# A recurrent cell with attention: scores also computed with the keys on partitions

**Profiler page.** How to read it: one execution, slowest core, us unless ns; L and a number is a source line. 1 busy time by engine, 2 the same in 40 slices (tenths; PEclk the granted TensorE clock), 3 DMA queues, 4 the chain that set the end, 5 groups by cost and what they waited for, 6 DMA issues and landing times.

```text
span 495.9 us, 18273 instructions; the slowest of 8 cores (491.1 to 495.9 us)
## 1 busy us (share of the span) xinstructions
PE 391.8 (79%) x7780; PEld 264.3 (53%) x7780; DVE 267.1 (54%) x1057; ACT 162.1 (33%) x598; POOL 56.8 (11%) x183
## 2 busy tenths in 40 slices
PE   3477887797888888899989988886798856557897
PEld 2365455553544554566656554444687634344575
DVE  0321656647575566667765565664264456363554
ACT  2026343322434332323332233343215243262111
POOL 1550015240111010430012002000100000000000
PEclk9985999977899997869996679996579555995789
DMA  8200343333220000000000000000000000000000
GB/s 223 75 4 1 87 117 111 111 78 96 84 75 3 3 3 3 2 3 3 3 4 1 3 3 3 1 3 2 2 0 3 1 2 0 1 3 1 1 2 11
DMA packets 3825, 14.04 MB, mean 28 GB/s; under 512 B 544, under 2 KB 672, under 8 KB 3488
## 3 DMA queue, kind: packets, MB, share of 16 engines
q1 hardware_dynamic: 3744, 12.87, 9.3%
HBM read 12.73 MB, written 0.13 MB: 26 GB/s over the span
## 4 chain that ended last, share of the span: by engine, by line
PE 49%; DVE 25%; ACT 14%; issue 8%; DMA 2%; POOL 1%; POOLq 0%; SPq 0%; DVEq 0%
PE ps L828 5%; PE ps L822 5%; PE ps L839 4%; PE ps L859 4%; ACT l_p L893 4%; DVE l_uv L873 3%; DVE l_pt L882 3%; ACT l_tt L889 3%; PE ps L304 2%; DVE l_ct L875 2%; ACT l_tc L891 2%; DVE l_tt L874 2%; DVE l_nmax L880 2%; PE ps L1098 2%; DVE l_hm L878 2%
## 5 line engine op out<-in xcount | busy, mean ns | idle before, releaser
L822 PE MATMUL ps<-l_fill 128*128 128x384 bf16 x222 | 55.8, 369 | 0.8 <-ACT ln_r L186 0.4
L839 PE MATMUL ps<-l_cq,l_hm 128*4 128x64 f32 x512 | 20.2, 234 | 24.6 <-DVE l_hm L878 24.3
L893 ACT ACTIVATE l_p<-ps,l_nmax 128x65 f32<-128x65 f32 x64 | 20.4, 318 | 53.1 <-DVE l_nmax L880 52.9
L873 DVE SCALAR_TENSOR_TENSOR l_uv<-l_tt 128x64 f32<-128x64 f32 x64 | 16.3, 255 | 35.1 <-ACT l_tt L889 35.1
L896 ACT ACTIVATE l_y<-ps,l_rcp 128x32 f32<-128x32 f32 x64 | 18.5, 289 | 39.7 <-PE ps L859 38.1
L889 ACT ACTIVATE l_tt<-ps 128x96 f32<-128x96 f32 x64 | 16.1, 252 | 45.3 <-PE ps L828 45.1
L828 PE MATMUL ps<-pack_lstm,l_attn 128*4 128x128 f32 x504 | 27.6, 294 | 3.1 <-DVE l_attn L885 1.7
L822 PEld LDWEIGHTS ps<-l_fill 128*128 128x128 bf16 x222 | 19.8, 106 | 18.7 <-issue 10.7
L844 PE MATMUL ps<-pack_lstm,l_hm 128*32 128x128 f32 x512 | 29.4, 303 | 0.0
L814 PE MATMUL ps<-pack_lstm,xn 128*4 128x128 f32 x512 | 28.8, 302 | 0.3 <-DVE xn L193 0.3
L881 DVE TENSOR_TENSOR l_ch<-l_cw,ps 128x256 f32<-128x256 f32 x64 | 26.9, 421 | 3.0 <-PE ps L844 2.8
(11 more groups left out here) (393 smaller groups left out, 863.9 us busy)
## 6 DMA issues: line engine op xcount, KB each, us to landing
pack_moe<-in_moe SPq DMA_DIRECT2D x16, 433.0 KB, 3.7
pack_lstm<-in_lstm SPq DMA_DIRECT2D x1, 1634.5 KB, 15.0
pack_attn<-in_attn SPq DMA_DIRECT2D x1, 1048.5 KB, 8.5
pack_mid<-in_mid SPq DMA_DIRECT2D x2, 485.5 KB, 3.6
pack_mid<-in_mid SPq DMA_DIRECT2D x2, 485.0 KB, 3.7
pack_first<-in_first SPq DMA_DIRECT2D x1, 448.0 KB, 3.4
pack_ffn<-in_ffn SPq DMA_DIRECT2D x1, 402.5 KB, 9.1
out_x<-pack_first SPq DMA_DIRECT2D x1, 128.0 KB, 1.7
```

Source lines behind the costliest of these rows:

```text
L822: nc.tensor.matmul(ps[:, SC, 128:128 + FILL], l_fill16[:, 0:128], l_fill16[:, 0:FILL], start=True, stop=True)
L839: mm = nc.tensor.matmul(score[32 * j:32 * j + B, 0:T], l_hm[:, cut(j, B)], l_cq[:, cut(j, T)], start=False, stop=True)
L873: nc.vector.scalar_tensor_tensor(l_uv[:, :, :], l_tt[:, 0:2, :], 1.0, l_tt[:, 2:5:2, :], ALU.add, ALU.mult).wait_op(l_tanh_ready, t + 1, G ...
L893: nc.scalar.activation(l_p[:, :], score, ACT.Exp, bias=l_nmax[:, :], accum_out=l_sum[:, :]).wait_op(l_max_ready, t + 1, GE).then_inc(l_exp ...
```

**Old kernel.**

- time, median of 3 runs: 497.1 us
- span of the profiled execution, slowest core: 495.9 us
- spans of the eight cores: 491.1 to 495.9 us
- granted TensorE clock, mean of the cores of either die: 0.844, 0.841
- busy share PE / DVE / ACT / POOL: 79% / 54% / 33% / 11%
- chain that ended last: PE / DVE / ACT / issue: 49% / 25% / 14% / 8%
- stretch 75 to 355 us: PE busy, granted clock: 233.2 of 280 us, 0.87
- from one L828 to the next on the chain, at 250.11 and 254.38 us: 4.27 us
- L873, a scalar_tensor_tensor of 128x64 on VectorE, mean: 255 ns

**Task.**

```python
g = [x_t, attn] @ W_ih.T + h @ W_hh.T + b_ih + b_hh    # 4 gates of 128
cell = sigmoid(f) * cell + sigmoid(i) * tanh(g_)
h = sigmoid(o) * tanh(cell)
scores = (c @ Wq) @ h                    # 64
p = softmax(scores)
attn = tanh(p @ c @ Wc + h @ Wh + b_out)   # Wout = [Wc, Wh]
```

**Modification.** The scores are computed twice: as before, in a row per sequence (now the 32 rows of a group all hold the same scores, with no mask), for the maximum alone; and with the keys on partitions, one column per sequence and half of the keys, in columns whose other groups hold -1e30 from the start. The exponential reads the second form and writes the operand of the context matmul directly. That operand's partner gets a column of ones, so the context matmul also gives the sum. The transpose of the probabilities, the matmul that spreads the sum, the mask matmuls and the addition of the h part before the context matmul are gone; the h part is now 32 columns wide, is copied to SBUF and added after the normalisation. VectorE transposes that result, and the tanh is applied to the transposed form, four columns wide. The matmuls of h into the next gates stand behind the context matmuls on TensorE, the h part waits for the maximum, and the filler behind the context is two matmuls instead of three.

```diff
         l_tt = sb("l_tt", [128, 5, 32])
         l_uv = sb("l_uv", [128, 2, 32])
         l_ct, l_ot = sb("l_ct", [128, 32]), sb("l_ot", [128, 32])
         l_tc = sb("l_tc", [128, B])
-        l_hm = sb("l_hm", [128, B * B])
-        l_h = l_hm[:, 0:B * B:B + 1]
-        l_nmax, l_sum, l_rcp = sb("l_nmax", [128, 1]), sb("l_sum", [128, 1]), sb("l_rcp", [128, 1])
-        l_p, l_pt = sb("l_p", [128, T + 1]), sb("l_pt", [128, T])
-        l_ch = sb("l_ch", [128, 2, D])
-        l_y = sb("l_y", [128, 32])
-        l_attn = sb("l_attn", [128, T, 32])
+        l_h = sb("l_h", [128, B])[:, :]
+        l_nmax, l_rcp = sb("l_nmax", [128, 1]), sb("l_rcp", [128, 1])
+        l_pt = sb("l_pt", [128, 2 * B])
+        l_hpart = sb("l_hpart", [128, 32])
+        l_hp_copied = sem("l_hp_copied")
+        l_y, l_yt = sb("l_y", [128, 32]), sb("l_yt", [128, 32])
+        l_attn = sb("l_attn", [128, T, B])
...
@@ -790,19 +790,23 @@
             pe.wait_ge(l_setup, L_SETUP)
             for bank in GATES:
                 nc.tensor.matmul(ps[:, bank, 0:288], l_zero16[:, 0:128], l_zero16[:, :], start=True, stop=True)
-            nc.tensor.matmul(ps[:, SC, L_TOTAL:L_TOTAL + 1], v["mean"], l_pone[:, :], start=True, stop=True)
+                nc.tensor.matmul(ps[:, bank, 288:289], v["mean"], l_pone[:, :], start=True, stop=True)
+                nc.tensor.matmul(ps[:, bank, L_TURNED:L_TURNED + 2 * B], l_groupmask[:, :], l_keymask[:, :], start=True, stop=True)
+            nc.tensor.matmul(ps[:, SC, L_PART:L_PART + 32], l_zero16[:, 0:128], l_zero16[:, 0:32], start=True, stop=True)
 
         l_pone = sb("l_pone", [128, 1])
 
         def l_pre_vector(dve):
             nc.vector.memset(l_pone[:, :], 1.0).then_inc(l_zeroed, 1)
             nc.vector.tensor_scalar(l_cq[:, :], ps[:, SC, 0:TOK], 0.5, None, ALU.mult).wait_op(l_pre_ready, 1, GE).then_inc(l_pre_copied, 1)
-            nc.vector.tensor_tensor(l_cw[:, :, :], ps[:, GATES[1], 0:256].rearrange("p (a b) -> p a b", a=2), spread(v["b_out"], 1, 2), ALU.add).wait_op(l_pre_ready, 2, GE).then_inc(l_pre_copied, 1)
-
-        score = ps[:, SC, 0:T + 1]
-        hpart = [ps[:, bank, 128:256] for bank in GATES]
-        ctxt = [ps[:, bank, 256:288] for bank in GATES]
-        total = ps[:, SC, L_TOTAL:L_TOTAL + 1]
+            dve.wait_ge(l_setup, L_SETUP)
+            nc.vector.tensor_tensor(l_cw[:, :, :, 0:32], ps[:, GATES[1], 0:256].rearrange("p (a b c) -> p a b c", a=2, b=4), spread(v["b_out"].rearrange("p (b c) -> p b c", b=4), 1, 2), ALU.add).wait_op(l_pre_ready, 2, GE).then_inc(l_pre_copied, 1)
+
+        L_TURNED = 292
+        score = ps[:, SC, 0:T]
+        hpart = ps[:, SC, L_PART:L_PART + 32]
+        ctxt = [ps[:, bank, 256:289] for bank in GATES]
+        turned = [ps[:, bank, L_TURNED:L_TURNED + 2 * B] for bank in GATES]
 
         def gates_of(t):
...
@@ -832,41 +836,37 @@
             if t + 1 < T:
                 l_gates_x(t + 1)
             l_fill(SHORT.get(3 * t, 0) if pending(3 * t) else FILL_BEFORE)
-            for j in range(4):
-                nc.tensor.matmul(score[32 * j:32 * j + 32], l_rowmask[:, cut(j, 32)], l_colmask[:, :], start=True, stop=False)
             meanwhile(3 * t)
-            for j in range(B):
-                mm = nc.tensor.matmul(score[32 * j:32 * j + B, 0:T], l_hm[:, cut(j, B)], l_cq[:, cut(j, T)], start=False, stop=True)
-                if j == 0:
+            for b in range(B):
+                mm = nc.tensor.matmul(score[32 * b:32 * b + 32, :], l_h[:, b:b + 1].broadcast_to([128, 32]), l_cq[:, cut(b, T)], start=True, stop=True)
+                if b == 0:
                     mm.wait_op(l_h_ready, t + 1, GE)
             mm.then_inc(l_scored, 1)
-            for b in range(B):
-                mm = nc.tensor.matmul(hpart[t % 2][32 * b:32 * b + 32], l_h[:, b:b + 1].broadcast_to([128, 32]), v["wout_h"], start=True, stop=True)
+            for k in range(2):
+                for b in range(B):
+                    mm = nc.tensor.matmul(turned[t % 2][32 * b:32 * b + 32, B * k + b:B * k + b + 1], l_cq[:, T * b + 32 * k:T * b + 32 * k + 32], l_h[:, b:b + 1],
+                                          start=True, stop=True)
+            mm.then_inc(l_st_ready, 1)
+            pe.wait_ge(l_max_ready, t + 1)
+            for j in range(4):
+                mm = nc.tensor.matmul(hpart[32 * j:32 * j + B, :], l_h, v["wout_h"][:, cut(j, 32)], start=True, stop=True)
             mm.then_inc(l_hp_ready, 1)
+            meanwhile(3 * t + 1)
+            for k in range(2):
+                for j in range(4):
+                    mm = nc.tensor.matmul(ctxt[t % 2][32 * j:32 * j + B, :], l_pt[:, cut(k, B)], l_cw[:, k, j, :], start=k == 0, stop=k == 1)
+                    if k == j == 0:
+                        mm.wait_op(l_exp_ready, t + 1, GE)
+            mm.then_inc(l_ctx_ready, 1)
             if t + 1 < T:
                 g = gates_of(t + 1)
                 for j in range(4):
                     nc.tensor.matmul(g[32 * j:32 * j + B], l_h, w_h[:, j, :], start=False, stop=False)
-            meanwhile(3 * t + 1)
-            for j in range(4):
-                mm = nc.tensor.matmul(total[32 * j:32 * j + B], v["rowsel"], l_sum[:, :], start=True, stop=True)
-                if j == 0:
-                    mm.wait_op(l_exp_ready, t + 1, GE)
-            mm.then_inc(l_sum_ready, 1)
-            pe.wait_ge(l_ch_ready, t + 1)
-            for k in range(2):
-                for j in range(4):
-                    mm = nc.tensor.matmul(ctxt[t % 2][32 * j:32 * j + B], l_pt[:, 32 * k:32 * k + B], l_ch[:, k, cut(j, 32)], start=k == 0, stop=k == 1)
-                    if k == j == 0:
-                        mm.wait_op(l_pt_ready, t + 1, GE)
-            mm.then_inc(l_ctx_ready, 1)
+            pe.wait_ge(l_hp_copied, t + 1)
             if pending(3 * t + 2):
                 meanwhile(3 * t + 2)
-                if 3 * t + 2 in SHORT:
-                    pe.wait_ge(l_rcp_ready, t + 1)
-                    l_fill(SHORT[3 * t + 2])
+                l_fill(SHORT.get(3 * t + 2, 0))
             else:
-                pe.wait_ge(l_rcp_ready, t + 1)
                 l_fill(FILL_AFTER)
 
...
@@ -878,11 +878,12 @@
             nc.vector.scalar_tensor_tensor(l_h, l_ot[:, 0:B], 1.0, l_tc[:, :], ALU.add, ALU.mult).wait_op(l_tc_ready, t + 1, GE).then_inc(l_h_ready, 1)
             meanwhile(3 * t)
             nc.vector.tensor_reduce(l_nmax[:, :], score, AX.X, ALU.max, negate=True).wait_op(l_scored, t + 1, GE).then_inc(l_max_ready, 1)
-            nc.vector.tensor_tensor(l_ch[:, :, :], l_cw[:, :, :], spread(hpart[t % 2], 1, 2), ALU.add).wait_op(l_hp_ready, t + 1, GE).then_inc(l_ch_ready, 1)
-            nc.vector.transpose(l_pt[:, :], l_p[:, 0:T]).wait_op(l_exp_ready, t + 1, GE).then_inc(l_pt_ready, 1)
-            nc.vector.reciprocal(l_rcp[:, :], total).wait_op(l_sum_ready, t + 1, GE).then_inc(l_rcp_ready, 1)
+            nc.vector.tensor_copy(l_hpart[:, :], hpart).wait_op(l_hp_ready, t + 1, GE).then_inc(l_hp_copied, 1)
             meanwhile(3 * t + 1)
-            nc.vector.transpose(l_attn[:, t, :], l_y[:, :]).wait_op(l_y_ready, t + 1, GE).then_inc(l_attn_ready, 1)
+            nc.vector.reciprocal(l_rcp[:, :], ctxt[t % 2][:, 32:33]).wait_op(l_ctx_ready, t + 1, GE).then_inc(l_rcp_ready, 1)
+            dve.wait_ge(l_hp_copied, t + 1)
+            nc.vector.scalar_tensor_tensor(l_y[:, :], ctxt[t % 2][:, 0:32], l_rcp[:, :], l_hpart[:, :], ALU.mult, ALU.add).wait_op(l_rcp_ready, t + 1, GE).then_inc(l_y_ready, 1)
+            nc.vector.transpose(l_yt[:, :], l_y[:, :]).wait_op(l_y_ready, t + 1, GE).then_inc(l_yt_ready, 1)
             meanwhile(3 * t + 2)
 
         def l_step_scalar(act, t, meanwhile):
@@ -890,10 +891,10 @@
             nc.scalar.activation(l_tt[:, 3, :], gates_of(t)[:, 96:128], ACT.Tanh, scale=0.5).then_inc(l_o_ready, 1)
             nc.scalar.activation(l_tc[:, :], l_ct[:, 0:B], ACT.Tanh, scale=0.5).wait_op(l_ct_ready, t + 1, GE).then_inc(l_tc_ready, 1)
             meanwhile(3 * t)
-            nc.scalar.activation(l_p[:, :], score, ACT.Exp, bias=l_nmax[:, :], accum_out=l_sum[:, :]).wait_op(l_max_ready, t + 1, GE).then_inc(l_exp_ready, 1)
+            act.wait_ge(l_st_ready, t + 1)
+            nc.scalar.activation(l_pt[:, :], turned[t % 2], ACT.Exp, bias=l_nmax[:, :]).wait_op(l_max_ready, t + 1, GE).then_inc(l_exp_ready, 1)
             meanwhile(3 * t + 1)
-            act.wait_ge(l_rcp_ready, t + 1)
-            nc.scalar.activation(l_y[:, :], ctxt[t % 2], ACT.Tanh, scale=l_rcp[:, :]).wait_op(l_ctx_ready, t + 1, GE).then_inc(l_y_ready, 1)
+            nc.scalar.activation(l_attn[:, t, :], l_yt[:, 0:B], ACT.Tanh).wait_op(l_yt_ready, t + 1, GE).then_inc(l_attn_ready, 1)
             meanwhile(3 * t + 2)
 
 
```

(34 more changed lines are left out.)

**After the run.** The kernel now needs 3.6% more time.

| | before | after |
|---|---|---|
| time, median | 497.47 us (496.35 to 498.03, 4 runs) | 514.63 us (513.71 to 516.33, 4 runs) |
| span of the slowest core | 495.9 us | 514.8 us |
| granted clock, median of either die | 0.844, 0.841 | 0.789, 0.794 |

The ratio is 1.0358, with a 95% interval of 1.0317 to 1.0399: slower by 3.6%, some 17 us. The spans and clocks of the two dies, and the chain that ended last, are these for the changed kernel.

The account below looks back on a forecast made before the run. The prediction took the recurrence's engine-to-engine chain of waits to set the pace, with TensorE seldom doing so. It summed 497.1 - 10 + 7 + 2 = 496 us, said 495 since some displaced work lands in steps with room, range 487 to 504.

Parts of the forecast that it names:

- normalise-and-add: Behind the context matmuls, new on the chain: about 0.24 us; with the reciprocal's 0.17 and their gaps, 0.45 us a step.
- chain of an undisturbed step: Engine-to-engine waits in the recurrence, 4.27 us a step: to become 0.16 us shorter, 10 us over 64 steps.
- eight-column exponential: Between scores and context: replaces the 0.42 us accumulating exponential with read-out, priced like the 4-column tanh at 0.21 us.
- terms of 0.61 and 0.45: Per recurrence step: 0.61 us leaves the chain (exponential, transpose, tanh, gaps), 0.45 comes on (reciprocal, normalise-and-add, gaps).
- The 64 steps of the kernel before: The recurrence, where the change acts: put at about 280 us of the span.
- background matmuls of the middle third: TensorE work between scores and context: delays the context by some 0.35 us in 20 steps, 7 us against the change.
- VectorE's background work ahead of the reciprocal: Middle-third work that hid before the last transpose, now ahead of the reciprocal: costs 2 us more.
- matmuls of the hidden state into the next gates: Moved behind the context, in a tail that grows by 0.36 us: cost nothing.
- The removed filler: Filler matmul behind the context: off the chain, so its removal was given no term in the sum.
- The strongest way to the other side: Middle-third work delays 40 steps rather than 20: 14 us against the 10, plus VectorE's 2, 503 us; slower had 0.31.
- the 10 us of gain: In the recurrence: net 0.16 us a step off the chain of waits, over 64 steps.

**Why the prediction was wrong.**

The forecast was 495 us, with 487 to 504 as the range; the changed kernel takes 514.6 against 497.5.

The change shortens the path from the scores to the context matmuls, and puts the reciprocal and a normalise-and-add behind them. The main cause of the loss is background matmuls in the middle of a step. The new order makes the wait between the scores and the context about 0.42 us shorter (1.00 to 0.58 from the maximum's start), holds the h part back until the maximum is known, and leaves the background work behind both. In 19 of the 64 steps the matmuls then stand between a finished exponential and the context: 0.95 us instead of 0.58 at full clock, 1.40 at half clock. With nothing changed but these matmuls placed ahead of the wait for the maximum, the time was 504.3 us, 10 of the 17 us back (1.8% slower than before instead of 3.6%). Beside it, the gain in the chain of an undisturbed step that was to pay for such costs did not exist.

Point by point:

- The chain of an undisturbed step was to be 0.16 us shorter, 10 us in all. This is the step that failed first: it is 4.27 us after and 4.26 before. The pieces were all there, but each price was too good. The eight-column exponential takes 0.27 us, not the 0.21 of a tanh of four columns. The four columns more are worth nothing (57 columns are worth 0.05 us); the tanh that was taken has a constant scale, and the exponential reads its bias from memory. The right neighbour was in the trace: a tanh of 32 columns takes 0.19 us with a constant scale and 0.29 with a scale from memory. The normalise-and-add takes 0.26, not 0.24, with a further 0.02 to 0.03 us for each new hand-over; the scores come 0.02 later. From the maximum to the context 0.42 were saved where 0.5 were forecast (1.0 to 0.5), and from there to the output 0.41 were added where 0.36 were. A net of 0.16 from terms of 0.61 and 0.45 was no more than the error of the terms. The 64 steps of the kernel before were put at about 280 us; they take 291.8.
- The background matmuls of the middle third were to delay 20 steps by 0.35 us, 7 us. The mechanism and the count were right, and the delay is 0.37 at full clock (14 steps a core); in the steps where the clock is halved (5 a core) it is 0.82. What was too small is the whole price: moving them away gave 10 us, 8 of them from the maximum to the context, and 3 in the stretch before the next gates.
- VectorE's background work ahead of the reciprocal was to cost 2 us. The stretch it stands in rose 6.5 us more than the undisturbed one. But with that work alone moved behind the last transpose the time was 516.0 us: it is not a cost of the place, since the work stands in the way in the new place too. It was undersized, and it can't be had back that way.
- The matmuls of the hidden state into the next gates behind the context were to cost nothing. On an undisturbed step that holds: from the output to the next tanh 0.523 before, 0.521 after. The removed filler was put at nothing as well; taken from the kernel before, one filler fewer made it 0.5% faster, so it was worth a little, and not a cost.
- The clock was not in the forecast at all. The mean went from 0.84 to 0.79, and the steps with a mean granted clock of 0.95 or more, that is nearly all at the 2.4 GHz level, from 347 to 199 of 504 over the eight cores; at the lower level the gate matmuls on the chain take 0.61 us instead of 0.45. The steps at 0.95 or more are 0.18 us longer than before (4.33 to 4.51), all steps 0.31 (4.57 to 4.88): times 63 that is 11.5 and 19.5 us, so by this estimate some 8 us come with the clock. With the background matmuls moved the two sums are 5.9 and 8.9 us (4.42 and 4.71), so only 3 come with the clock: the two costs are not separate, and half of what the move gave came by way of steps below full clock. Two fillers more did raise the clock, to 0.80 and 0.81, and took nothing off the time (514.1 us), so the clock can't be bought back there.

The strongest way to the other side was named rightly, as the middle-third work delaying more steps, but with 503 us as its end: it took the 10 us of gain for granted, which did not exist, and knew nothing of the clock.

With the matmuls moved, the kernel is still 1.8% slower than before (1.0112 to 1.0243), and the 64 steps take 9 us more. Of these, some 7.5 lie between the context and the attention output, in what the steps take there over undisturbed ones (1.4 us before, 9.1 after the move). The trace of that kernel separates VectorE's background work from the clock: the stretch takes 1.32 us without that work and 1.47 with it at full clock, 1.41 and about 1.56 at half clock. So the work costs 0.15 us in some 47 steps, about 7 us, and the low clock 0.09 in some 13, about 1 us. Moving the work as well took 7.0 us off the stretch, but 4.1 came back in the gap before the next gates and in the cell update, and the time stayed (503.8 us).

What stays open is why the clock fell. That the same TensorE work is spread over a longer time with more waits fits, but no run tested it; the removed filler is not enough, since taken alone from the kernel before it left the clock at 0.85. An order in which the h part does not wait for the maximum was not run either. Its output and the scores that the maximum reads lie in one PSUM bank; the Trainium skill, "PSUM — Partial Sum Buffer", section on bank collisions, says that two engines may not use one bank in the same 32 partitions at once, which no run here shows.

**What to carry to other kernels.**

A shorter wait on the critical chain is also a smaller hole for the work that was hidden in it. Before moving a chain's links, list what every in-order engine runs inside each hole and where the new waits stand in its program order; work whose inputs are ready belongs ahead of a new wait, not behind it. And a gain that is the difference of two sums three or four times its size may be nothing at all, and should be allowed for as such. Price a small operation by one of the same kernel with the same kinds of operands (source in PSUM, scale or bias from memory), not by one with as few columns.

**What the runs showed of the hardware.**

An exponential on ScalarE with PSUM as source and a bias from memory took 318 ns for 65 columns and 268 ns for 8: 57 columns are worth 50 ns, the rest is fixed. A tanh of 32 columns from PSUM took 192 ns with a constant scale and 288 ns with a scale from memory. Reading out the accumulated sum, which only the older form needs, is an instruction of 0.19 us that starts 0.11 us before the exponential ends by the trace; the two took 0.42 us together against 0.32 for the exponential alone. So of the 0.15 us that the exponential gained on the chain, 0.10 are the read-out and 0.05 the columns.

Two fillers more in every step gave 0.01 to 0.02 of granted clock and no time; one filler fewer in the kernel before gave 0.5% of time and no change of clock. The share of steps at full clock and the time did not move together.
